# Loading and splitting the first shared rows inside the end of attention 0, without a barrier for TensorE

### What is the reference?

```
x = x + xattn0(layernorm(x), ctx)    # softmax((q @ k.T) / 16) @ v, added to its input, @ Wo.T + bo
x = x + ffn0(layernorm(x))           # shared geglu for all tokens + the expert of argmax(x @ Wg)
x = x + xattn1(layernorm(x), ctx)    # softmax((q @ k.T) / 16) @ v
x = x + ffn1(layernorm(x))           # silu(xq @ gate) * (xq @ up), quantised, @ down

def geglu(x, w1, w2, w3): return gelu(x @ w1) * (x @ w2) @ w3     # 256 -> 1024 -> 256
def weight_fake_quant(w): scale = max(abs(w), axis=1) / 127; return clip(round(w / scale), -128, 127) * scale
```

### What does the change do?

Eight edits. The split of the shared expert's piece 1 (`shared_high(1, 1)`, `shared_low(1, 1)`) goes from the setup to step -1 of attention 0. Units 0 to 3 of `turn_quantised` run in step 8 in place of steps 7 and 8, and unit 5 and the row of the down scales in the middle of step 8. The dense products go from 4 to 2 and from 2 (6 in step 7) to 1 in each step before the last. Rows of batch 0 are loaded from DRAM when seven batches are stored and all are scored, into a buffer that has moved by 4 KB so that nothing live lies under it. ScalarE makes their high part at the start of step 8, ahead of the copies of the turned weights, and VectorE their low part at its end. TensorE, ScalarE and VectorE count themselves into `attend0_done` without waiting (`leave_phase`); TensorE waits instead for the split pieces, the copied weights and the kept logits, and VectorE waits for all five where the router's choice begins. The sigmoid of the clip factors is computed in the setup.

```diff
@@ -129,6 +129,10 @@
         eng.drain().then_inc(sem(name), 1)
         eng.wait_ge(sem(name), engines)
 
+    def leave_phase(eng, name):
+
+        eng.drain().then_inc(sem(name), 1)
+
 
     base = -(-nc.sbuf_base // 64) * 64
     top = [base]
@@ -284,11 +288,11 @@
 
 
     here = region(early_at, ring_at)
+    s_hid_at = early_at
+    s_hid = [here(f"s_hid{n}", [P, SEQ], F32) for n in range(2)]
     sx = here("sx", [P, KC, SEQ], F32)
     sx_hi = here("sx_hi", [P, KC, SEQ], F32R)
     sx_lo = here("sx_lo", [P, KC, SEQ], F32R)
-    s_hid_at = early_at + 12 * 1024
-    s_hid = [here(f"s_hid{n}", [P, SEQ], F32) for n in range(2)]
     here = region(arena_at, limit)
     s_hi = [here(f"s_hi{n}", [P, SEQ], F32R) for n in range(4)]
     s_lo = [here(f"s_lo{n}", [P, SEQ], F32R) for n in range(4)]
@@ -381,17 +385,26 @@
         def store_rows(i):
             at_least(sp, "route_xT", i + 1)
             sp.dma_start(rowsT_dram[ds(i * P, P), :], xn2T[:, :, :].rearrange("p k n -> p (k n)")).then_inc(sem("rows_stored"), 16)
-        repeat(sp, B, store_rows)
+        def load_rows(i):
+            at_least(sp, "sx_lo", i)
+            sp.dma_start(sx[:, :, :].rearrange("p k n -> p (k n)"), rowsT_dram[ds(i * P, P), :]).then_inc(sem("sx_loaded"), 16)
+
+        store_rows(0)
+        with sp.Fori(1, B - 1) as i:
+            store_rows(i)
+        sp.wait_ge(sem("at_scored"), B)
+        sp.wait_ge(sem("rows_stored"), 16 * (B - 1))
+        load_rows(0)
+        store_rows(B - 1)
         sp.wait_ge(sem("rows_stored"), 16 * B)
         sp.wait_ge(sem("rows_zeroed"), 16)
         sp.wait_ge(sem("values_placed1"), 32)
         end_phase(sp, "attend0_done")
 
 
-        def load_rows(i):
-            at_least(sp, "sx_lo", i)
-            sp.dma_start(sx[:, :, :].rearrange("p k n -> p (k n)"), rowsT_dram[ds(i * P, P), :]).then_inc(sem("sx_loaded"), 16)
-        repeat(sp, EARLY + 1, load_rows)
+        load_rows(1)
+        with sp.Fori(2, EARLY + 1) as i:
+            load_rows(i)
         end_phase(sp, "shared_done", 4)
 
 
@@ -491,7 +504,6 @@
         shared_low(0, 0)
         load_piece(0, 2, 0, 1)
         rstd_of("ln0", 0, 0)
-        shared_low(1, 1)
         end_phase(pool, "setup_done")
 
 
@@ -511,6 +523,7 @@
                 split_rows(s + 1, _, 0)
                 split_rows(s + 1, _, 1)
             if isinstance(s, int) and s == -1:
+                shared_low(1, 1)
                 shared_low(2, 0)
                 pool.wait_ge(sem("piece_split"), 3)
                 pool.memset(zeros[:, :], 0.0).then_inc(sem("zeros_made"), 1)
@@ -772,13 +785,13 @@
                 if second:
                     pe.wait_ge(sem("values_placed0"), 32)
                     pe.wait_ge(sem("values_dve"), 2)
-                if n == 0 and isinstance(s, int) and s >= B - 1:
-                    for u in ((0,), (1, 2))[s - B + 1]:
+                if n == 0 and isinstance(s, int) and s == B:
+                    for u in range(3):
                         turn_quantised(u)
                 if second:
                     pe.wait_ge(sem("turned_dve"), 3)
-                if n == 0 and (not isinstance(s, int) or s < B - 1):
-                    keep_busy_early(0, 4)
+                if n == 0 and s < B:
+                    keep_busy_early(0, 2)
                 stages = [(turn_probs, b), (turn_rows, f)]
                 for turn, i in (stages if n == 0 else stages[::-1]):
                     if has(i):
@@ -810,7 +823,7 @@
                     if isinstance(s, int) and s == B:
                         turn_quantised(3)
                     at_least(pe, "route_xT", h)
-                    keep_busy_early(6, 2 if not isinstance(s, int) or s < B - 1 else 6)
+                    keep_busy_early(6, 1 if s < B else 6)
                     at_least(pe, "ln1_done", h + 1)
                     for k in range(KC):
                         for j in range(TB):
@@ -828,6 +841,11 @@
                     bias_scores(1, 6)
                 if n == 0 and isinstance(s, int) and s == B:
                     turn_quantised(4)
+                    turn_quantised(5)
+                    pe.wait_ge(sem("down_diag"), 1)
+                    for k in range(KC):
+                        ins = pe.matmul(ps[:, 2, k * P:(k + 1) * P], ones_f[:, :], diag[:, k, :], start=True, stop=True)
+                    ins.then_inc(sem("down_row_ps"), 1)
                 if n == 0 and has(h):
                     at_least(pe, "route_xT", h + 1)
                     at_least(pe, "at_pT", after(n, min(h + 2, B) if isinstance(h, int) else h + 2))
@@ -840,12 +858,10 @@
                 turn_third(B - 1)
 
         attend(0)
-        turn_quantised(5)
-        pe.wait_ge(sem("down_diag"), 1)
-        for k in range(KC):
-            ins = pe.matmul(ps[:, 2, k * P:(k + 1) * P], ones_f[:, :], diag[:, k, :], start=True, stop=True)
-        ins.then_inc(sem("down_row_ps"), 1)
-        end_phase(pe, "attend0_done")
+        leave_phase(pe, "attend0_done")
+        pe.wait_ge(sem("piece_split"), 3)
+        pe.wait_ge(sem("w_copied"), 6)
+        pe.wait_ge(sem("logits_kept"), B)
 
         def count_tokens():
 
@@ -1073,6 +1089,7 @@
         act.copy(turned["k0"][:, :, :].rearrange("p k c -> p (k c)"), ps[:, 2, :]).then_inc(sem("turned_act"), 1)
         shared_high(0, 0, 16)
         act.wait_ge(sem("small_loaded"), 16 * N_SMALL)
+        act.activation(clip_sig[:, :], clips[:, :], ACT.Sigmoid)
         act.wait_ge(sem("keys_ps"), 1)
         add_bias(keyT[0], 6, 1)
         add_bias(valT0, 0, 2)
@@ -1080,8 +1097,12 @@
         act.wait_ge(sem("scores_ps"), 1)
         keep_scores(0, 2)
         act.copy(score_b[0][:, :], ps[0:1, 5, :]).then_inc(sem("scores_act"), 1)
-        shared_high(1, 1, 16)
         end_phase(act, "setup_done")
+
+        def shared_rows_high(i):
+            at_least(act, "sx_loaded", 16 * (i + 1))
+            at_least(act, "s_up", i * MC)
+            act.copy(sx_hi[:, :, :], sx[:, :, :]).then_inc(sem("sx_hi"), 1)
 
         def normalised(i, dst, tiles=range(TB)):
 
@@ -1126,6 +1147,7 @@
                 if n == 0 and not has(h) and has(f + 1):
                     first_rows(0, f + 1)
                 if n == 0 and isinstance(s, int) and s == -1:
+                    shared_high(1, 1, 16)
                     shared_high(2, 0, 32)
                     act.wait_ge(sem("keys_ps"), 2)
                     add_bias(keyT[1], 6, 4)
@@ -1134,8 +1156,10 @@
                     keep_scores(1, 6).then_inc(sem("scores_act"), 1)
                     act.wait_ge(sem("scores_ps"), 3)
                     act.copy(score_b[1][:, :], ps[0:1, 6, :]).then_inc(sem("scores_act"), 1)
-                if n == 0 and isinstance(s, int) and s >= B - 1:
-                    for u in ((0,), (1, 2, 3))[s - B + 1]:
+                if n == 0 and isinstance(s, int) and s == B:
+                    act.wait_ge(sem("at_out1"), B)
+                    shared_rows_high(0)
+                    for u in range(4):
                         copy_quantised(u)
                 if has(h):
                     if n == 0:
@@ -1155,6 +1179,11 @@
                         normalised(h, xn3).then_inc(sem("xn3_ready"), 1)
                 if n == 1 and has(g):
                     copy_third(g)
+                if n == 0 and isinstance(s, int) and s == B:
+                    copy_quantised(4)
+                    copy_quantised(5)
+                    act.wait_ge(sem("down_row_ps"), 1)
+                    act.copy(down_row[:, :], ps[:, 2, 0:C])
                 if n == 0 and has(h):
                     at_least(act, "logits_ps", h + 1)
                     act.copy(logits[:, ds(h * TB, TB), :], ps[:, 3, 0:TB * E].rearrange("p (j e) -> p j e", j=TB))\
@@ -1166,18 +1195,7 @@
                 copy_third(B - 1)
 
         attend(0)
-        copy_quantised(4)
-        copy_quantised(5)
-        act.wait_ge(sem("down_row_ps"), 1)
-        act.copy(down_row[:, :], ps[:, 2, 0:C])
-        act.activation(clip_sig[:, :], clips[:, :], ACT.Sigmoid)
-        end_phase(act, "attend0_done")
-
-
-        def shared_rows_high(i):
-            at_least(act, "sx_loaded", 16 * (i + 1))
-            at_least(act, "s_up", i * MC)
-            act.copy(sx_hi[:, :, :], sx[:, :, :]).then_inc(sem("sx_hi"), 1)
+        leave_phase(act, "attend0_done")
 
         def shared_batch(i, more=True):
             for m in range(MC):
@@ -1190,7 +1208,6 @@
                 at_least(act, "s_hid", n + 1)
                 at_least(act, "s_down", n - 3)
                 act.copy(s_hi[m % 4][:, :], s_hid[m % 2][:, :]).then_inc(sem("s_hi"), 1)
-        shared_rows_high(0)
         repeat(act, EARLY, shared_batch)
         end_phase(act, "shared_done", 4)
 
@@ -1381,6 +1398,10 @@
         dve.wait_ge(sem("small_loaded"), 16 * N_SMALL)
         keep_values(0, 6, bo_row)
         end_phase(dve, "setup_done")
+
+        def shared_rows_low(i):
+            at_least(dve, "sx_hi", i + 1)
```

(10 more changed lines are left out.)

### Where does the old version spend its time?

How to read it: one execution, slowest core, us unless ns; L and a number is a source line. 1 busy time by engine, 2 the same in 40 slices (tenths; PEclk the granted TensorE clock), 3 DMA queues, 4 the chain that set the end, 5 groups by cost and what they waited for, 6 DMA issues and landing times.

```text
span 1088.6 us, 18102 instructions
## 1 busy us (share of the span) xinstructions
PE 987.1 (91%) x5552; PEld 783.8 (72%) x5553; DVE 527.6 (48%) x1038; ACT 403.1 (37%) x674; POOL 454.1 (42%) x277
## 2 busy tenths in 40 slices
PE   6799987999999989999999999999999789877764
PEld 3567765788788877888888888888878667632233
DVE  2377851644834432233333323332245468839987
ACT  3333323232323322323232323232223257557585
POOL 3544430077700009270788582871078042115212
PEclk9999987899999998999999999999999979969999
DMA  9560001033300002240233323230022011100028
GB/s 307 165 221 22 38 39 59 25 121 145 116 19 19 19 5 75 89 144 25 67 140 123 128 67 106 97 108 27 20 88 72 1 39 59 59 0 0 1 29 126
DMA packets 49365, 81.95 MB, mean 75 GB/s; under 512 B 5553, under 2 KB 37297, under 8 KB 49329
## 3 DMA queue, kind: packets, MB, share of 16 engines
q0 software_dynamic: 14928, 43.52, 12.9%
q1 hardware_dynamic: 32192, 37.69, 10.6%
q10 hardware_dynamic: 2208, 0.28, 0.2%
HBM read 53.95 MB, written 26.48 MB: 74 GB/s over the span
## 4 chain that ended last, share of the span: by engine, by line
PE 77%; DVE 8%; issue 5%; ACT 5%; DMA 2%; POOL 1%; POOLq 0%; DVEq 0%; ACTq 0%; SPq 0%
PE ps L908 20%; PE ps L869 15%; PE ps L935 10%; PE ps L650 10%; PE ps L880 6%; PE ps L916 3%; PE ps L798 3%; PE ps L641 2%; PE ps L646 1%; PE ps L757 1%; DMA stage<-in_L_ffn_w1s_dram 1%; DVE s_lo L1553 1%; PE ps L923 1%; ACT h_all L1274 1%; ACT sx_hi L1180 1%
## 5 line engine op out<-in xcount | busy, mean ns | idle before, releaser
L473 POOL TENSOR_TENSOR ring<-stage,ones_f 128x2048 fp32r<-128x2048 f32 x27 | 97.8, 3623 | 228.9 <-DVEq L129 112.8
L869 PE MATMUL ps<-sx_hi,ring 128*128 128x512 f32 x512 | 172.4, 403 | 10.5 <-DVE sx_lo L1541 8.3
L908 PE MATMUL ps<-ring,x_hi 128*128 x624 | 179.2, 409 | 2.5 <-DVE x_lo L1577 2.5
L1567 DVE TENSOR_TENSOR hid<-ps,gelu 128x512 f32<-128x512 f32 x78 | 53.9, 692 | 164.8 <-ACT gelu L1200 164.8
L908 PEld LDWEIGHTS ps<-ring,x_hi 128*128 128x128 f32 x624 | 113.0, 191 | 25.2 <-issue 3.0
L475 POOL TENSOR_TENSOR ring<-stage,ring 128x2048 fp32r<-128x2048 f32 x27 | 125.2, 4636 | 2.1
L869 PEld LDWEIGHTS ps<-sx_hi,ring 128*128 128x128 f32 x512 | 98.7, 193 | 32.5 <-issue 8.5
L935 PE MATMUL ps<-ring,hT_hi 128*128 x624 | 116.8, 288 | 1.2 <-DVE hT_lo L1571 1.2
L1200 ACT ACTIVATE gelu<-ps 128x512 f32<-128x512 f32 x78 | 46.6, 598 | 175.9 <-PE ps L908 175.9
L869 PE MATMUL ps<-sx_lo,ring 128*128 128x512 f32 x256 | 102.8, 401 | 0.0
L1571 DVE TENSOR_TENSOR hT_lo<-ps,hT_hi 128x512 fp32r<-128x512 f32 x78 | 53.4, 686 | 95.2 <-ACT hT_hi L1205 95.2
(11 more groups left out here) (252 smaller groups left out, 1757.8 us busy)
## 6 DMA issues: line engine op xcount, KB each, us to landing
stage<-in_L_ffn_W_dram POOLq DMA_DIRECT2D x24, 1024.0 KB, 6.1
rows_dram<-zeros SPq DMA_DIRECT2D x1, 4992.0 KB, 16.8
xb<-rows_dram SPq DMA_DIRECT2D x39, 128.0 KB, 2.0
y_dram<-y_sb SPq DMA_DIRECT2D x39, 128.0 KB, 1.7
rowsT_dram<-xn2T SPq DMA_DIRECT2D x8, 512.0 KB, 2.6
sx<-rowsT_dram SPq DMA_DIRECT2D x8, 512.0 KB, 3.3
out_dram<-x_sb SPq DMA_DIRECT2D x7, 512.0 KB, 3.0
out_dram<-y_q POOLq DMA_DIRECT2D x7, 512.0 KB, 6.2
```

The lines of the kernel that those rows point to most:

```text
L473: pool.tensor_tensor(out=hi, in0=stage[:, n, :], in1=ones_f[:, 0:1].to_broadcast([P, PIECE]), op=ALU.mult).then_inc(sem("hi_split"), 1)
L869: ins = pe.matmul(ps[:, 2 * q + m % 2, :], shared_piece(buf, q, part, k, m * P, P), xs[:, k, :], start=(k == 0 and part == 0 and xs is sx_ ...
L908: ins = pe.matmul(ps[:, 2 * half + u, :], xs[:, k, :], ring_flat[:, ds(w + at, HALF)], start=(k == 0 and xs is x_hi and part == 0), stop=( ...
L1567: dve.tensor_tensor(out=hid[half][:, :], in0=ps[:, 2 * half + 1, :], in1=gelu[half][:, :], op=ALU.mult).then_inc(sem(f"hid{half}"), 1)
```

### How fast was the old version?

| | before |
|---|---|
| median of 3 runs | 1086.73 us |
| lowest and highest | 1081.69, 1087.41 us |
| the profiled execution, its own time | 1090.22 us |
| span of the profiled execution | 1088.6 us |
| busy: TensorE, VectorE, ScalarE, GpSimd | 91%, 48%, 37%, 42% of the span |
| share of the chain of waits on TensorE | 77% |
| mean granted clock of TensorE | 0.956 of full speed |

### What happened to the run time?

New time over old: 0.9896, so faster.

| | before | after |
|---|---|---|
| median (10 runs each) | 1087.55 us | 1077.53 us |
| lowest and highest | 1081.69, 1092.95 us | 1066.88, 1082.82 us |
| the profiled execution, its own time | 1090.22 us | 1081.91 us |
| span of the profiled execution | 1088.6 us | 1080.1 us |
| mean granted clock in it | 0.956 | 0.948 |

The ratio of after to before is 0.9896, 95% interval 0.9858 to 0.9934: the change makes the kernel faster by 1.0%, or 11 us, about half of what was forecast. The profiled execution after is one of its slowest; an estimate from its own ten executions: the three at a mean clock of 0.951 or less took 1081.4 us on average, the other seven 1074.1.

A forecast was written before the change was run, and what follows sets the result against it. The prediction took TensorE to set the pace in attention 0, its work broken by three waits. Savings of 3 + 5.5 + 6.4 + 8 = 23 us, less 1.5 us, gave 1065 us, range 1056 to 1077.

The forecast's parts named there:

- four terms: Savings on TensorE's chain in attention 0: setup 3, dense products 5.5, step 7 6.4, barrier 8 us.
- 1.5 us taken off: Allowance against the 23 us saved, for tightly timed steps of attention 0 where VectorE may now set the pace.
- The barrier: End of attention 0: rows ready before TensorE ends its last step; 5 us idle and 3 of slow clock saved.
- the price: Step 8: ScalarE waits for the load ahead of its weight copies, holding TensorE some 2 us.
- The fear that this wait drops the clock: Step 8 and first shared products: some 15 us more; with delayed row splits, 1090 us; chance of slower 0.02.
- The dense products: Attention 0: three fewer in each of some seven steps, five fewer in step 7, 0.22 us each; about 5.5 us saved.
- The setup term: End of setup: piece 1's split moved into step -1 runs beside other work, nobody waits for it; 3 us saved.
- Step 7: Turning moved to step 8: about 3 us of the wait for quantised weights and 3.4 of the slow stretch go.

### Why was the prediction half right?

The forecast was 1065 us, with a range of 1056 to 1077: 23 us less by four terms and 1.5 us taken off. Measured were 1077.53 us, at the upper edge of the range, and 11 us less by the ratio, 0.9896 (0.9858 to 0.9934). The direction was right, but each of the four terms measured less than forecast, and one of them has the wrong sign in the traces.

**The main cause of the gain is the end of attention 0: the barrier in front of the shared expert is gone, its first rows are loaded and split during the last step, and the turning of the first unit of quantised weights no longer waits in step 7.** With the barrier and the late load put back alone, the kernel's ratio to before went from 0.9896 to 0.9957, which is 6.6 us (uncertainty 4.7), and in the traces the stretch around the barrier took 37.2 us in place of 32.2 to 33.5. With the first unit put back into step 7 alone, the traces give 5 us and the times 3.8 (uncertainty 5). Only the barrier is clear of the noise by the times.

**The barrier was forecast at 8 us, and it is worth 4 to 5 us by the traces.** In the trace before, TensorE idled 8.33 us ahead of the first shared product and then ran 6.4 us at 0.53 of its clock; after, it idled 0.47 us. The forecast named the price: ScalarE waits for the load ahead of its copies of the turned weights, and TensorE waits for those, 2.40 us where 2 were forecast. It had not counted that the 5.4 us behind that wait would run at 0.53. The fear that this wait drops the clock for the whole last step and the shared products did not come true in that trace: the clock was 1.00 from 183.3 us on, the first 6.4 us of shared products included. In two other traces without the barrier those ran at 0.73.

**The dense products were over-sized: 5.5 us forecast, about 2 measured.** The forecast took the products that nobody reads, 0.22 us each, as pure work on the chain, three fewer in each of seven steps and five fewer in step 7. (In step 7 they are three fewer, since two new ones stand at its start; with the two steps in which only the front ones fall away, the total of 25 comes to the same 5.5 us.) With 22 of them, 4.8 us, cut alone in the kernel before, they gave 2.2 us (0.2 to 4.1). At full clock a step went from 13.76 to 13.37 us, 0.39 and not 0.66, since TensorE then waits 0.12 us for the probabilities and starts them more slowly. That a loss of clock through the cut was the reason for the missing gain, my theory after the first comparison of the traces, fell: with the products restored alone the changed kernel was not faster (ratio to before 0.9934, against 0.9896).

**The setup term is the step that failed: 3 us forecast, none measured.** The forecast moved the split of a piece of the shared expert's weights out of the setup, and two of its assumptions were wrong. It had VectorE, done at 33.84 us, as the last of the other engines and left out that SyncE has two DMAs to issue behind it; the start came only 1.4 us earlier than with the split in the setup (33.81 against 35.20). And it expected nobody to wait for the two splits that now follow one another on GpSimd. In three traces a VectorE instruction beside them takes 4.73 or 4.74 us in place of 0.53, and step 0 takes 18.8 to 18.9 us in place of 15.5: 3.3 us lost for 1.4 gained. By the times, the kernel with the split put back alone is 3.1 us faster than the changed one (ratio 0.9867, 4 runs, median 1071.56 us; uncertainty 5.2), which is not clear of noise.

Nobody forecast that the start of attention 0 itself can be slow. In the trace after, TensorE ran at 0.50 for the first 12.2 us, all of it busy, and turned the first probabilities 19.3 us after the start; with the split in the setup it was 14.8 us. It is not so in every execution: of the four traces with the split moved and nothing added ahead of the start, two turned the first probabilities after 14.2 and 14.6 us, two after 19.3 and 19.4. A kernel that only kept TensorE busy in the 3.2 us ahead of the start had a clock of 1.00 there and 13.4 us to the first probabilities. So the slow start is one of TensorE's clock; whether keeping it busy always prevents it is not shown by one trace.

Executions with a mean clock of 0.951 or less are 4 to 8 us longer than the others of their kernel. They came in 14 of 39 executions with the split moved, in 3 of 57 with it in the setup, and in none of 6 with TensorE kept busy, which chance alone would give once in 14 times. So the moved split goes with low clocks, but the way from one to the other is open: the profiled execution of the kernel with the barrier put back has the slow start, and yet a mean clock of 0.956 and the shortest time of its ten. Why a wait of 3.2 us is followed by 12 us at half clock in some executions, where the traces with a wait of 4.7 us have 3 to 4 us of it, no run shows.

The Trainium skill, TensorE: Matmul & The Clock Gate, Part 1, says that TensorE's clock is set by how busy the engine has recently been. The kernel that kept TensorE busy ahead of the start agrees (1.00 behind it); the 12.2 us at 0.50 in which TensorE was busy for 12.19 are not what this sentence leads one to expect. The same part of the Trainium skill says that the number of slow products at a start varies from run to run of one kernel. The ten executions after agree in that their mean clock lies between 0.948 and 0.961.

**Step 7 was over-sized: 6.4 us forecast, 3.8 measured** (uncertainty 5; 5 us in the traces), with the first unit of the weights put back into step 7 alone. The wait of 3.74 us for the quantised weights did go, as forecast (0.71 us was left). The 3.4 us for the slow stretch behind it did not, in the trace after: step 7 ran at 0.57 there, and the products for one half of the output took 5.50 us as before. The forecast took that low clock for a consequence of the wait. In the trace of the kernel with the barrier the clock did stay at 1.00, and step 7 took 10.9 us; in the four other traces without a unit in step 7 it took 14.9 to 16.4 us.

The sum of the parts as measured alone, 6.6 + 2.2 + 0 + 3.8 = 12.6 us, stands against 11 us in all. In the one profiled execution after, 10 us were lost in steps -1 to 6; that is more than the median shows, as it was one with a low clock (0.948).

What is open: each difference between the changed kernel and a variant of it, but for the barrier, is within its noise, so the shares of the other parts are rough. That the total came to the edge of the stated range owes much to the width of that range, 21 us: neither the loss in step 0 nor the slow start was forecast.

### What carries over to other kernels?

A barrier between two phases costs the work that could have crossed it and the slow start behind it; look which buffer and which transfer really tie the phases, load the next phase's first input under the last step, and put that wait behind the copies that TensorE needs at once. Before moving work out of a setup, look which engine would end the setup then, and what runs beside the work at its new place: here 1.4 us were gained at the start and 3.3 lost one step later. Filler products meant to hold TensorE's clock are to be valued by trying, in both directions: here half of them were neither pure work nor needed. Where one program's times spread by 1%, list the granted clock of every execution before explaining a difference from one trace, and compare kernels by their ratios to one that ran beside both.

### What did the runs show of the hardware that was not expected?

- TensorE's clock fell to half in stretches in which it was never idle: step 6 after was 15.60 us busy out of 15.60 at a granted clock of 0.82, and the start of attention 0 was 12.19 of 12.20 us busy at 0.50.
- VectorE's TENSOR_SCALAR on 128x704 f32 elements took 4.73 or 4.74 us beside GpSimd's second TENSOR_TENSOR in a row, and ended 0.4 us behind it, in the three traces where it started beside it; elsewhere in these traces it took 0.53 or 0.59 us. In the two traces with the slow start it was the TENSOR_TENSOR in front of it that was stretched, to 3.76 and 3.65 us.
- With the dense products restored, the kernel's times come in two groups that the mean granted clock tells apart: five executions at 0.947 to 0.951 took 1081.0 to 1084.0 us, and seven at 0.955 to 0.965 took 1071.4 to 1077.9 us.
- The table load of ScalarE for the exponential, which the sigmoid in the setup now forces, took 1.28 us at the start of attention 0 and delayed nothing: ScalarE idled 4.15 us ahead of that exponential.
